# GpSimd's low halves of keys and values at experts 4 and 5, and the bias rows prepared before the experts

## The edit

The bias rows are transferred right after the weights of keys and values, on a semaphore of their own. ScalarE scales them to float32 and rounds them to float16, after the values' high half and before it waits for the norm. GpSimd subtracts these two directly after the power of the norm, before the experts. GpSimd's low half of the keys moves from its step 6 to step 4, that of the values to step 5; its own two operations on the rows, scaling and rounding, are gone. VectorE's last wait counts one transfer where it counted two.

```diff
             sp.dma_start(wkv[:, :], a["wkv"]).then_inc(in_kv, 16)
+            sp.dma_start(rows[:, :], a["rows"]).then_inc(in_rows, 16)
...
             sp.dma_start(late[:, :, :], a["late"].rearrange("p (a c) -> p a c", a=2)).then_inc(in_late, 16)
-            sp.dma_start(rows[:, :], a["rows"]).then_inc(in_late, 16)
...
             act.activation(pick16[:, :], const("pick"), ACT.Copy).then_inc(mask_ready, 1)
+            act.wait_ge(in_rows, 16)
+            act.activation(rows64[:, :], rows[:, :], ACT.Copy, scale=WS)
+            act.activation(rows16[:, 0], rows[:, :], ACT.Copy, scale=WS).then_inc(rows_hi, 1)
             act.wait_ge(ln_out, 1)
...
             power(1, 1)
 
+            pool.wait_ge(rows_hi, 1)
+            pool.tensor_tensor(rows16[:, 1], rows64[:, :], rows16[:, 0], ALU.subtract).then_inc(rows_ready, 1)
+
             for e in range(NE + 1):
...
-                if e == KEYS_AT:
+                if e == 4:
                     pool.wait_ge(kv_ready, 1)
                     pool.tensor_tensor(k16[:, 1], kT[:, :, :], k16[:, 0], ALU.subtract).then_inc(k_lo, 1)
+                if e == 5:
                     pool.wait_ge(vhi_ready, 1)
...
-            pool.wait_ge(in_late, 32)
-            link("pool", pool, pool.tensor_scalar(rows64[:, :], rows[:, :], WS, None, ALU.mult))
-            link("pool", pool, pool.tensor_copy(rows16[:, 0], rows64[:, :]))
-            pool.tensor_tensor(rows16[:, 1], rows64[:, :], rows16[:, 0], ALU.subtract).then_inc(rows_ready, 1)
...
-            dve.wait_ge(in_late, 32)
+            dve.wait_ge(in_late, 16)
```

More of the change, by code:

```diff
@@ L240, in chip_program @@
             "xf_hi", "xf_lo", "gate_sum", "gate_ready", "x3b_ready", "fin_ready"))
-        rows_ready, xmean_ready = sem("rows_ready"), sem("xmean_ready")
+        rows_ready, xmean_ready, in_rows, rows_hi = sem("rows_ready"), sem("xmean_ready"), sem("in_rows"), sem("rows_hi")
         steps = {n: [sem(f"{n}_step"), 0] for n in ("dve", "pool")}
```

## What the kernel has to compute

```python
x = x + graph_mask(ctx_512, layernorm(x), Wq, Wk, gamma)       # scores of ctx, kept where in the row's top 76 of 256
x = x + experts(layernorm(x), router, 16 experts, top 4)       # gate/up with bias and clamp, down
x = x + attention(layernorm(x), ctx_512, Wq, Wkv, Wout)        # 16 heads, causal
x = x + ffn(layernorm(x), ...)                                 # below

def ffn(x, ...):                                               # x: [4, 256, 256]
    thought = layer_norm(x)[:, -1, :] @ agg_w + agg_b
    for _ in range(4):
        t = gelu(layer_norm(thought) @ d1_w + d1_b)
        thought = thought + t @ d2_w + d2_b
    broadcast = (thought @ bc_w + bc_b)[:, None, :]            # bc_b: one of the two bias rows
    out = x + sigmoid(x @ gate_w + gate_b) * broadcast         # gate_b: the other
    return layer_norm(out)
```

## Baseline

| | before |
|---|---|
| median of 3 runs | 120.86 us (120.37 to 120.98) |
| profiled execution, slowest core (core 2) | 118.8 us |
| other cores of that execution | 115.7 to 118.5 us |
| PE busy | 104.6 us (88%) |
| DVE busy | 86.9 us (73%) |
| ACT busy | 63.3 us (53%) |
| POOL busy | 31.5 us (27%) |
| rows L1015, L1016, L1017 on POOL | 49.34 to 53.54 us |
| keys and values L1009, L1011 on POOL | 46.69 to 49.36 us |

### Profiler output for the unedited kernel

How to read it: one execution, slowest core, us unless ns; L and a number is a source line. 1 busy time by engine, 2 the same in 40 slices (tenths; PEclk the granted TensorE clock), 3 DMA queues, 4 the chain that set the end, 5 groups by cost and what they waited for, 6 DMA issues and landing times.

```text
span 118.8 us, 2996 instructions; the slowest of 8 cores (115.7 to 118.8 us)
## 1 busy us (share of the span) xinstructions
PE 104.6 (88%) x1140; PEld 84.5 (71%) x1140; DVE 86.9 (73%) x317; ACT 63.3 (53%) x150; POOL 31.5 (27%) x50
## 2 busy tenths in 40 slices
PE   6799999976997999999999999999796999769910
PEld 1477753675987999998999998863374899556700
DVE  0189999254975945899999971778999988867361
ACT  4211838990998566886577781114889822111100
POOL 4120687796000224990000000200001101114210
PEclk9999999999999999999999999999999555555555
DMA  3889999999999999872857000000000000000001
GB/s 101 105 243 323 325 285 332 329 352 354 333 328 328 350 332 314 305 178 66 220 169 177 19 0 0 6 0 0 0 0 6 3 6 0 6 0 6 0 0 44
DMA packets 5135, 17.65 MB, mean 149 GB/s; under 512 B 705, under 2 KB 1089, under 8 KB 5122
## 3 DMA queue, kind: packets, MB, share of 16 engines
q1 hardware_dynamic: 5122, 17.47, 47.7%
HBM read 17.34 MB, written 0.13 MB: 147 GB/s over the span
## 4 chain that ended last, share of the span: by engine, by line
PE 56%; DVE 18%; POOL 9%; issue 9%; ACT 4%; POOLq 1%; DVEq 0%
PE bank L491 14%; PE bank L509 8%; POOL slots L965 5%; PE bank L345 4%; DVE mx L1330 4%; PE bank L488 4%; PE bank L623 3%; DVE chain L1165 2%; PE bank L734 2%; PE bank L741 2%; PE bank L395 2%; PE bank L400 2%; PE bank L636 2%; DVE slots L1172 1%; PE bank L682 1%
## 5 line engine op out<-in xcount | busy, mean ns | idle before, releaser
L491 PE MATMUL bank<-xn,slots 128*128 128x129 f32 x192 | 23.7, 276 | 0.5 <-DVE xn L1096 0.3
L491 PEld LDWEIGHTS bank<-xn,slots 128*128 128x128 f32 x192 | 22.4, 191 | 0.8 <-issue 0.8
L345 PE MATMUL bank<-ones 128*128 128x512 f16 x30 | 11.3, 525 | 1.2 <-POOL mhalf L948 1.2
L509 PE MATMUL bank<-h,slots 128*128 128x129 f32 x88 | 11.4, 276 | 0.0
L509 PEld LDWEIGHTS bank<-h,slots 128*128 128x128 f32 x88 | 10.5, 191 | 0.0
L835 ACT ACTIVATE g<-bank,gb 128x129 f32<-128x129 f32 x24 | 7.4, 360 | 5.4 <-PE bank L491 5.4
L1165 DVE SCALAR_TENSOR_TENSOR chain<-stage,chain 128x512 f16<-128x512 f32 x13 | 9.4, 749 | 0.6 <-ACT chain L872 0.6
L965 POOL TENSOR_TENSOR slots<-slots 128x1536 f16<-128x1536 f32 x3 | 9.3, 3103 | 1.6 <-ACT slots L788 1.6
L1022 POOL TENSOR_TENSOR crstd<-cvar,mhalf 128x1 f32<-128x1 f32 x5 | 2.7, 547 | 25.7 <-DVE cvar L1267 25.7
L1145 DVE TENSOR_SCALAR u<-bank,ub 128x129 f32<-128x129 f32 x24 | 7.2, 343 | 3.0 <-PE bank L491 3.0
L872 ACT ACTIVATE chain<-stage 128x512 f16<-128x512 f32 x13 | 7.8, 619 | 2.7 <-DMA stage<-in_chain 2.7
(11 more groups left out here) (292 smaller groups left out, 229.2 us busy)
## 6 DMA issues: line engine op xcount, KB each, us to landing
slots<-in_experts SPq DMA_DIRECT2D x16, 768.0 KB, 18.7
stage<-in_chain SPq DMA_DIRECT2D x13, 256.0 KB, 3.7
pack<-in_pack SPq DMA_DIRECT2D x1, 605.0 KB, 8.4
late<-in_late SPq DMA_DIRECT2D x1, 256.0 KB
ctx<-in_ctx SPq DMA_DIRECT2D x1, 192.5 KB, 2.4
xT<-in_xT SPq DMA_DIRECT2D x1, 129.0 KB, 2.4
wkv<-in_wkv SPq DMA_DIRECT2D x1, 128.0 KB, 3.5
out_x<-slots SPq DMA_DIRECT2D x1, 128.0 KB, 1.7
```

The costliest lines, as they stand in the source:

```text
L345: pe.matmul(b[:, :], ones16[:, :], ones16[:, :].unsqueeze(1).broadcast_to([P, 4, P]), start=True, stop=True)
L491: mm = pe.matmul(o, w32(e, which, kt, m), x[:, kt, :], start=(kt == 0), stop=(kt == KT - 1))
L509: mm = pe.matmul(o, w32(e, 2, kt, m), h[e % RING][:, kt, :], start=False, stop=(last and m == kt == KT - 1))
```

## Measured

Change in run time: +0.8%.

| | before | after |
|---|---|---|
| median of 4 runs | 120.77 us (120.37 to 120.98) | 121.60 us (121.53 to 121.94) |
| ratio, 95% interval | | 1.008 (1.0058 to 1.0103) |
| profiled execution, slowest core | 118.8 us | 119.7 us |
| other cores of it | 115.7 to 118.5 us | 115.9 to 119.7 us |
| POOL busy, slowest core | 31.5 us | 28.6 us |

The change made the kernel 0.8% slower, where 120.5 us had been forecast. GpSimd has 2.9 us less to do, and that bought nothing in the end. The kernel before has one more time here (120.67 us) than in the table of before.

What follows compares the result with a forecast made beforehand. TensorE was taken to bound the kernel where the change acts, saturated to 73 us but for one break. Sum: 120.86 - 0.4 (break closed) + 0.05 (logits instruction beside GpSimd's subtraction), about 120.5 us; range 119.9 to 121.3 us.

Steps and rivals of the forecast that it cites:

- the break before expert 11 and its price: TensorE's wait at 55.83 us, called expert 10's: closes once GpSimd's work from 46.69 to 53.54 us leaves, -0.4 us.
- ScalarE's part costs nothing: ScalarE's 2.8 us idle stretch before the norm's output: two added one-partition operations, about 0.6 us each, cost little.
- the short one mostly gets in: +0.0 to +0.1 us: Before expert 1: VectorE's 0.24 us logits instruction, starting at 28.70 us beside GpSimd's 1.21 us subtraction, is mostly not held.
- VectorE's instructions with one input in PSUM kept their length: Token scaling behind the logits instruction: reads a PSUM bank, and such instructions kept their length beside GpSimd's.
- bad case: Logits instruction held until about 29.9 us, expert 1 some 0.75 us later, 121.2 us; slower by over 0.5%: 0.20.

## Looking back

### Why the prediction was wrong

**Main cause.** The change put GpSimd's subtraction on the bias rows (1x512, 1.14 us) at 28.7 us, right where VectorE prepares the tokens for expert 1. VectorE's next instruction, on the router's logits, took 1.12 instead of 0.24 us beside it. That lengthened TensorE's idle time before expert 1 from 0.26 to 0.77 us, and on four of eight cores TensorE's clock then fell from 2.4 to 1.2 GHz for about 3.4 us. Expert 1's products took 3.67 instead of 2.02 us there, and the slowest core sets the time. With this one subtraction put 6.5 us later and all else as changed, no core's clock fell and the kernel took 120.01 and 120.07 us, against 121.6 us. With the subtraction left where it was and two products without use filling TensorE's wait, no core's clock fell either and it took 120.35 to 120.83 us.

**Right: the break before expert 11 and its price.** The forecast was that TensorE loses about 0.4 us where it waits for a VectorE slowed by GpSimd, and that this closes. From start to start it went from 3.06 to 2.68 us, and VectorE's two chunk operations ahead of it from 2.18 to 1.29 us. The expert's number was off by one (it was called expert 10). Either part of the change would have done: with the bias rows' part alone the break was gone, and with keys and values alone too, since either frees GpSimd some 3 to 4 us earlier. The moved low half of the values stretches a score of VectorE to 1.34 us at 45.88 us, which costs nothing there: experts 5 to 10 take 13.28 us, and 13.27 us before.

**Right: ScalarE's part costs nothing.** The estimate was about 0.6 us for each of the two new operations, in an idle stretch. They took 0.61 us each and ended at 28.09 us, 2.29 us before ScalarE's next work.

**Wrong, the first step that failed: "the short one mostly gets in: +0.0 to +0.1 us".** VectorE's logits instruction (128x16, 0.24 us) was to start 0.04 us after GpSimd's subtraction and keep its length. It started 0.05 to 0.08 us after it, took 1.11 or 1.12 us on every core and ended 0.02 to 0.04 us after the subtraction. The two start times were right. What was guessed was who wins, and the trace of before, core 2, had rows of both kinds, GpSimd's first and VectorE's second.

```profile
46.69 1.41 POOL L1009 TENSOR_TENSOR k<-kT,k 128x512 f16<-128x512 f32 x1
...
49.34 1.93 POOL L1015 TENSOR_SCALAR rows<-rows 1x512 f32<-1x512 f32 x1
51.34 0.91 POOL L1016 CAST rows<-rows 1x512 f16<-1x512 f32 x1
```

```profile
46.99 1.39 DVE L1152 SCALAR_TENSOR_TENSOR u<-u,scB 128x258 f32<-128x258 f32 x1
...
50.85 0.60 DVE L1145 TENSOR_SCALAR u<-bank,ub 128x129 f32<-128x129 f32 x2
51.37 0.41 DVE L1160 TENSOR_TENSOR h<-t,u 128x258 f32<-128x258 f32 x1
```

An h product of VectorE (two SBUF inputs) that started 0.03 us after GpSimd's cast kept its 0.41 us, and a score 0.30 us behind the keys' subtraction was stretched from 0.42 to 1.39 us. For a start 0.04 us behind neither row decides.

The Trainium skill, "SBUF — State Buffer", section "Who interferes with whom", says that a VectorE instruction with two SBUF inputs contends with a GpSimd instruction that reads SBUF, and that issue order decides who is blocked, not the shape of the operation. For the subtraction the trace agrees: 16 columns waited 0.88 us for one partition's 512. Two other pairs differ from it, and there the measurement decides: the h product above kept its 0.41 us behind the cast, and in the kernel after the first of the two logits instructions kept 0.23 us though it started 0.26 us into GpSimd's power. No run here shows why. VectorE's instructions with one input in PSUM kept their length, as the forecast took from the rows: the two at 50.85 us, beside GpSimd's scaling of the rows, took 0.60 us, and 0.60 us with GpSimd idle.

**Wrong in size: the price of the hold itself.** The bad case was put at +0.75 us for expert 1. It was +0.50 us (core 2, from 29.91 to 30.41 us). The logits instruction grew by 0.88 us, and 0.41 us of it fell into VectorE's wait for TensorE's spread of the norm. Against the bad case, the subtraction ended at 29.77 us and not at 29.9, and the logits instruction 0.04 us behind it, where the 0.75 us leave room for its own 0.24 us from there. With expert 11's 0.4 us regained, the hold alone nearly cancels: three cores that were held but kept their clock took 118.1 to 118.4 us, no longer than comparable ones before (118.3 to 118.8 us).

**Wrong, the larger step: no term for the clock.** Neither the sum nor the bad case had one. On a core where it fell, expert 2 started 3.47 us after expert 1, not 1.86 us: +1.61 us. That is the larger part of the loss, and it needs nothing of this change: the kernel before, with nothing but a 0.93 us VectorE instruction added at this place, idled 0.72 us there, showed the low clock on three cores and took 122.11 to 122.62 us. It is this missing term that carries the time out of the forecast range of 119.9 to 121.3 us: held but with its clock kept by the two filling products, the kernel took 120.35 to 120.83 us. The idle time before expert 1 is not the only one in this stretch; TensorE waits 1.14 us for GpSimd's power just ahead. Before, none of the four cores that waited 0.94 to 1.14 us and then 0.26 us fell; with 1.14 and 0.77 us four of seven did.

The Trainium skill, "TensorE: Matmul & The Clock Gate", section "What's actually happening", says that the clock is granted by a hardware monitor of recent activity whose rhythm runs freely and does not start with the kernel. That fits cores 0, 2 and 6, which idled as long as cores 1, 3, 4 and 5 within 0.01 us and kept the full clock; no run here shows the rhythm itself.

**The sum as it was.** On a core with the low clock: +0.56 us to expert 1, +1.39 us from there to expert 5 (1.61 us of clock, 0.2 us of it absorbed by waits that were there anyway), -0.38 us before expert 11, and some -0.4 us more until the end, which no run separated: 118.5 to 119.7 us.

### What to carry to other kernels

Before moving work of GpSimd into a quiet stretch, look at what VectorE does in the very next microsecond there and whether it stands on TensorE's path; a tiny instruction with two SBUF inputs behind a long GpSimd one can wait for all of it. Price a delay that makes TensorE idle longer not only with its length: look for idle times close by, and at the granted clock of every core, as one core that falls is enough to set the time. If the delay can't be avoided, a few products without use in the wait can keep the clock: here two of them took back about 1 us.

### What was not expected of the hardware

- Idle times of 1.14 and 0.77 us, with 0.9 us of products between them, were enough to bring the clock to 1.2 GHz for about 3.4 us on four of the seven cores that had both; with 1.15 and 0.33 us none of five fell.
- The wait close by seems to count. Over three kernels, the changed one, the one with the bias rows' part alone and the one with the added VectorE instruction, 18 profiled cores idled 1.00 us or more for the power and then 0.72 to 0.77 us, and 8 fell. Six cores that idled as long before expert 1, but at most 0.61 us for the power, all kept the full clock. No run varied the first wait alone.
- A GpSimd power on 128x1 (0.54 to 0.55 us) did not hold a VectorE instruction with two SBUF inputs that started in the middle of it (0.23 us at 28.45 us), while a subtraction on 1x512 held the next one for 0.88 us.
- The kernel before was also measured at 121.48 and 122.01 us, with a core at 119.4 and one at 119.9 us. These executions were not profiled; whether its clock falls in this stretch now and then too stays open.
